# First layer's query and key rows: sent on chip into their row tiles instead of through memory

## The chip, the core and the metric

One Trainium2 chip; the kernel runs on one of its cores. The metric is the device time in microseconds (us) of one launch. Of the kernel before there are three runs: 753.59, 762.14 and 762.98 us, median 762.14 us.

## The reference, cut to what matters

Sixteen batches of 128 channels by 256 tokens go through four residual blocks. Only the first block's query and key are touched by the change:

```
def layer(x, ctx, mask, Wq, bq, Wk, bk, Wv, bv):      # 16 heads of 8 channels
    t = layernorm(x, axis=-1)
    q = Wq @ t + bq;  k = Wk @ ctx + bk;  v = Wv @ ctx + bv
    dot = q_h.T @ k_h / sqrt(8)                        # per head and batch, 256 x 256
    dot = mask * dot - (1 - mask) * 1e6
    return concat_h(v_h @ softmax(dot).T * mask)

x = x + tanh(g_xattn[0]) * layer(x, ctx, ...)          # layer 0: masked, 16 heads, projections
x = x + tanh(g_ffn[0]) * ffn0(layernorm(x))            # top half of 128 rows: 256-1024-256, gelu
x = x + tanh(g_xattn[1]) * attention1(layernorm(x), ctx, ctx)   # layer 1: 8 heads, no projections
x = x + tanh(g_ffn[1]) * ffn1(layernorm(x))            # gate, up, down 256-688-256 from a 16-entry table
```

## The kernel before, in words

The batches are worked on in eight pairs, p = 0 to 7 (512 columns each). There are 16 attention stages, (layer, pair), in the order FLOW: (0,0) (0,1) (0,2) (1,0) (0,3) (1,1) and so on. Every engine walks a list of steps that was written out ahead, `ORDER`, one list each for SP, PE, ACT, DVE and POOL. A step is a name, a pair and a part (`exp0.4.2` is the third of 16 exp steps of layer 0, pair 4), and it waits on semaphores before it works. No engine skips ahead in its list, so the list's order is what an engine does next even where something later is ready. SP issues all DMAs.

**Row tiles.** Scores need about float32 precision from a fast matmul type, so each query and key is split into a high and a low part, and a head's rows are stacked on 32 partitions: three groups of 8 rows (query: high, high, low; key: high, low, high), then two rows of ones or mask terms, then two rows of the softmax shift. Head h = 4b + g sits at partitions 32g to 32g + 31, block b of the tile `QT[0][p % 2]` or `KT[0][p % 2]`, each [128 partitions, 4 blocks, 512] (1 MB). The projection leaves heads in plain order, channel 8h + d on partition 8h + d, so that rows must move between partitions.

**How a key comes into its tile before.** PE `key0.p` (L632, two parts, out `pa<-ctx,wk`), ACT `key0b.p` (L933, bias, into the tile `khl`), POOL `splitk0.p` (L1282 the mask product, L1248 the high part, L1250 the low part). SP `storek0.p` then waits for all three and issues three stores of 256 KB to the scratch tensor `k_rows` in memory, and one of 64 KB with the two mask rows (`k_rows<-ngs`). SP `loadk0.p` waits until the four have landed and brings 1 MB back into `KT`. Queries go the same way with three stores and one load. The spare rows of the scratch tensors are filled with ones by `fixed_rows` (L496), for layer 0 with a source of 16 partitions, for layer 1 with a source of 8 partitions.

**What waits for the rows.** PE's `exp0.p` holds both the exp scores of pair p and the max scores of pair p + 1; its first part waits for the rows of pair p + 1 and for the shift rows of pair p (`shift0.p`, two sends of 32 KB from `orows` straight into `QT`, to 4 partitions each). DVE reduces the max scores (L1089), ACT does the exponentials (L957).

**What a key waits for.** `khl` is one tile for both layers: ACT's `key0b.p` waits until the stage before it in FLOW has stored its keys, and POOL's `splitk1.p` does the same. `loadc0.p` (context, and mask rows `mrA`, `mden`) waits for `reciprocals_ready` of pair p - 2, which comes from the chain out0 (outputs stored in memory), `gather0` (brought back as `Dn` and `Oc`), `invert0` (reciprocals on DVE, stored), `spread0`. So the key of pair p + 2 hangs on the outputs of pair p, and the stage exp0 of pair p + 1 hangs on that key.

**Fillers.** `lut` steps build the last block's weights from the table with 144 x 3 matmuls, spread over the first 250 us. `hold_*` steps are matmuls on the identity with no use but to keep PE active; the list has 387 of them. ACT's output buffer `OG` has two halves; `out0` for one half waits until the store of that half, two parts before, has landed.

The few lines that the sends of `shift0` consist of, the only on-chip send before the change:

```
for j, src in enumerate((chi, clo)):
    sp.dma_start(f32(QT[i][p % 2][L.KMAX + j::L.ROWS, :, :]), f32(src[0:L.H, :]))
```

Of the kernel before, what the change touches and what calls it, by code (L numbers as in the profile page):

```python
# [18 lines left out]
N = NB * T  # L19
# [80 lines left out]
def program(engine):  # L100

    for step in ORDER[engine].split():
# [9 lines left out]
        loadc0.0 loadx.0 loadx.1 storeq0.0 storek0.0 loadx.2 loadc0.1 loadq0.0 loadk0.0 loadc1.0 storeq0.1 weights.0 weights.1 storek0.1 loadk0.1  # L112
        loadq0.1 shift0.0 weights.2 weights.3 out0.0.0-1 storeq0.2 out0.0.2-3 gather0.0 invert0.0 loadc0.2 spread0.0 loadq0.2 loadx.3 storek0.2
        shift0.1 loadk0.2 storek1.0 out0.1.0-1 storeq1.0 loadk1.0 loadq1.0 out0.1.2 storeq0.3 out0.1.3 gather0.1 invert0.1 loadc0.3 spread0.1 loadq0.3
        loadx.4 storek0.3 loadk0.3 shift0.2 shift1.0 loadc1.1 storek1.1 loadk1.1 out0.2 storeq0.4 storeq1.1 out0.2.1-2 loadq1.1 out0.2.3 gather0.2
        invert0.2 loadc0.4 spread0.2 out1.0 loadq0.4 out1.0.1 loadx.5 storek0.4 gather1.0 shift0.3 invert1.0 loadk0.4 loadc1.2 spread1.0 storek1.2
        loadk1.2 out0.3.0-1 storeq0.5 storeq1.2 loadq1.2 shift1.1 out0.3.2-3 gather0.3 loadq0.5 invert0.3 loadc0.5 spread0.3 loadx.6 storek0.5
        shift0.4 loadk0.5 out1.1.0-1 gather1.1 loadc1.3 invert1.1 shift1.2 spread1.1 add3.0 storek1.3 out0.4 storeq0.6 loadk1.3 storeq1.3 out0.4.1
        loadq1.3 out0.4.2-3 gather0.4 loadq0.6 loadc0.6 invert0.4 spread0.4 loadx.7 storek0.6 shift0.5 loadk0.6 out1.2.0-1 loadc1.4 gather1.2 shift1.3
        invert1.2 spread1.2 storek1.4 add3.1 loadk1.4 storeq0.7 out0.5.0-1 storeq1.4 loadq1.4 out0.5.2-3 gather0.5 loadc0.7 invert0.5 spread0.5  # L120
        loadq0.7 storek0.7 out1.3.0-1 loadk0.7 shift0.6 gather1.3 loadc1.5 invert1.3 spread1.3 storek1.5 out0.6 add3.2 loadk1.5 shift1.4 storeq1.5
        out0.6.1 loadq1.5 shift0.7 out0.6.2-3 gather0.6 invert0.6 loadc1.6 spread0.6 out1.4.0-1 gather1.4 invert1.4 spread1.4 out0.7 shift1.5 out0.7.1
        add3.3 storek1.6 loadk1.6 out0.7.2-3 gather0.7 invert0.7 spread0.7 loadc1.7 storeq1.6 loadq1.6 storek1.7 out1.5.0-1 loadk1.7 gather1.5
# [12 lines left out]
        exp0.1.7 down2.0.4-7 exp0.1.8 spread.0.0-1 pv0.1.2-3 lut.0.105 exp0.1.9 lut.0.106-108 exp0.1.10 lut.0.109-110 exp0.1.11 lut.0.111 pv0.1.4
        exp0.1.12 lut.0.112 hold_query0.3.1 exp0.1.13 lut.0.113 pv0.1.5 exp0.1.14 lut.0.114-115 exp0.1.15 pv0.1.6-7 lut.0.116 max1.0 lut.0.117-119
        max1.0.1 lut.0.120-121 max1.0.2 lut.0.122-123 max1.0.3 lut.0.124-125 hold_query0.3.5 max1.0.4 lut.0.126-127 max1.0.5 key0.3.0-1 lut.0.128
        max1.0.6 lut.0.129-133 value0.3.0-1 lut.0.134 max1.0.7 turnmax0.2 lut.0.135-139 rank.1 lut.0.140-142 values1.0 lut.0.143 pick.1 exp0.2
        turnmax1.0 up2.1.0-3 exp0.2.1 up2.1.4-5 hold_shift1.0.2 exp0.2.2 up2.1.6-7 query0.4 exp0.2.3 pv0.2 down2.1 exp0.2.4 query0.4.1 down2.1.1  # L140
        exp0.2.5 down2.1.2 pv0.2.1 exp0.2.6 down2.1.3-4 exp0.2.7 down2.1.5-7 exp0.2.8 spread.1.0-1 pv0.2.2-3 exp0.2.9 hold_query0.4.8 hold_query0.4.1
        exp0.2.10 hold_query0.4.7 exp0.2.11 pv0.2.4 hold_query0.4.2 exp0.2.12 pv0.2.5 hold_query0.4.2 exp0.2.13 hold_query0.4.8 exp0.2.14 pv0.2.6
        hold_query0.4.1 exp0.2.15 hold_query0.4.5 pv0.2.7 exp1.0 hold_query0.4.8 hold_query0.4.3 exp1.0.1 hold_query0.4.3 max1.1 exp1.0.2
        hold_query0.4.5 max1.1.1 exp1.0.3 pv1.0 hold_query0.4.2 exp1.0.4 max1.1.2 pv1.0.1 exp1.0.5 max1.1.3 hold_query0.4.4 exp1.0.6 hold_query0.4.1
        max1.1.4 pv1.0.2 exp1.0.7 key0.4.0-1 max1.1.5 pv1.0.3 value0.4.0-1 max1.1.6 turnmax0.3 hold_mlp0.1.8 hold_mlp0.1.5 values1.1 hold_mlp0.1.8
        hold_mlp0.1.2 rank.2 max1.1.7 hold_value1.1.8 hold_value1.1.8 hold_value1.1.1 pick.2 turnmax1.1 up2.2.0-3 exp0.3 up2.2.4-5 query0.5 exp0.3.1
        query0.5.1 up2.2.6-7 exp0.3.2 pv0.3 down2.2 exp0.3.3 down2.2.1-2 pv0.3.1 exp0.3.4 down2.2.3 turn3.0 down2.2.4-5 exp0.3.5 up3.0.0-1 exp0.3.6
# [105 lines left out]
def flamingo_kernel(nc, a, out):  # L253
    with ExitStack() as ctx:
# [1087 lines left out]
```

## Time and profile before

| | |
|---|---|
| Runs | 753.59, 762.14, 762.98 us |
| The profiled execution's own time | 764.42 us |
| Its span, first to last instruction | 762.6 us |
| PE, DVE, ACT, POOL busy | 87%, 64%, 39%, 23% of the span |
| Mean granted TensorE clock | 0.953 |
| DMA | 100.53 MB, mean 132 GB/s |

All times of rows are microseconds from the start of the span. In a timeline or a chain the first number is the start, the second the duration; DMA rows of SP show the issue, and DMA rows in the chain run from the issue to the landing. L632 is the helper through which nearly all matmuls go, so groups are told apart by their tiles. In rows of windows the first two numbers are the stretch and its length, and the last two are the share of time in which the 16 DMA engines were busy and the GB/s that they moved.

### The profile page before, as it was taken

To read this page: it belongs to the slowest core of one execution; us is meant where nothing else is said; L and a number is where in the kernel's file an instruction comes from. 1 tells how busy PE (TensorE), PEld (TensorE's weight loads), DVE (VectorE), ACT (ScalarE), POOL (GpSimd) and SP (SyncE) were. 2 spreads that over 40 slices of the span, in tenths; PEclk is the share of its full clock that TensorE was granted. 3 is DMA by queue.
4 is the path that set the end of the run, shared out by engine and by line. 5 is a ranking of instruction groups with operands and counts; after the bars stand their busy time and mean duration, and the time that the engine had idled before them with its cause. 6 is when DMAs were issued, how large, how long until landed. Compare 5 with 4: busy or idle time off the path is not lost.

```text
span 762.6 us, 13260 instructions
## 1 busy us (share of the span) xinstructions
PE 666.5 (87%) x5227; PEld 403.8 (53%) x5227; DVE 486.8 (64%) x918; ACT 298.1 (39%) x404; POOL 177.3 (23%) x180
## 2 busy tenths in 40 slices
PE   4899798997888878998989899789989998989887
PEld 2454335643464564556546555556545655656555
DVE  5896458775876478766856687478746466535133
ACT  1104331641065525542554255425546642233301
POOL 3600004310243042322521143102401341401000
PEclk9999899999999999998997899988989999999999
DMA  6768535055515661655453535564141435221100
GB/s 177 257 197 220 105 92 171 2 165 176 182 58 180 190 185 48 205 170 157 138 185 117 160 96 168 174 174 139 57 146 58 154 88 164 88 85 60 43 28 15
DMA packets 63022, 100.53 MB, mean 132 GB/s; under 512 B 10464, under 2 KB 20704, under 8 KB 62960
## 3 DMA queue, kind: packets, MB, share of 16 engines
q1 hardware_dynamic: 62960, 99.68, 43.4%
q8 instruction: 42, 0.69, 0.4%
q14 instruction: 20, 0.16, 0.1%
HBM read 56.02 MB, written 42.86 MB: 130 GB/s over the span
## 4 chain that ended last, share of the span: by engine, by line
PE 52%; DVE 14%; DMA 13%; issue 11%; POOL 3%; ACT 3%; SPq 3%; POOLq 0%; DVEq 0%; ACTq 0%
PE pg L632 20%; PE pf L632 9%; PE pv L632 8%; PE mxp L632 8%; DVE mx L1089 5%; PE pa L632 3%; PE exq L632 3%; DMA Dc<-recips 2%; DMA mden<-in_mrow 2%; DMA QT<-orows 2%; ACT P L957 2%; DMA KT<-k_rows 1%; DMA k_rows<-xnf 1%; DMA QT<-q_rows 1%; DVE stat L1004 1%
## 5 line engine op out<-in xcount | busy, mean ns | idle before, releaser
L1089 DVE TENSOR_REDUCE mx<-mxp 128x4 f32<-128x1024 f32 x180 | 220.0, 1222 | 120.6 <-PE mxp L632 118.6
L957 ACT ACTIVATE P<-exq 128x1024 f32<-128x1024 f32 x188 | 192.4, 1024 | 162.3 <-PE exq L632 150.5
L632 PE MATMUL mxp<-KT,QT 26*128 26x256 f32 (+1 forms) x720 | 93.7, 338 | 46.1 <-issue 29.7
L632 PEld LDWEIGHTS mxp<-KT,QT 26*128 26x128 f32 (+1 forms) x720 | 57.2, 194 | 100.6 <-issue 51.7
L632 PE MATMUL pv<-P,V 128*16 128x256 f32 (+1 forms) x1536 | 101.8, 386 | 1.6 <-ACT P L957 1.3
L632 PE MATMUL exq<-QT,KT 28*128 28x256 f32 (+1 forms) x752 | 98.6, 341 | 2.0 <-ACT P L957 1.5
L632 PE MATMUL pg<-V,arena 128*128 128x512 bf16 (+1 forms) x288 | 72.3, 390 | 0.9 <-ACT wu L924 0.8
L632 PEld LDWEIGHTS exq<-QT,KT 28*128 28x128 f32 (+1 forms) x752 | 59.6, 194 | 24.2 <-issue 12.3
L1259 POOL TENSOR_TENSOR rstd<-rstd,mhalf 128x2 f32<-128x2 f32 x32 | 23.5, 736 | 201.2 <-DVE rstd L1011 200.8
L632 PEld LDWEIGHTS pv<-P,V 128*16 128x16 f32 (+1 forms) x1536 | 37.7, 101 | 42.7 <-issue 11.5
L632 PE MATMUL pg<-arena,wg 128*128 128x256 f32 (+1 forms) x180 | 52.6, 417 | 8.8 <-DVE arena L1224 6.5
L632 PE MATMUL pg<-wd,arena 128*128 128x256 f32 x192 | 52.8, 401 | 2.5 <-DVE arena L1224 2.5
L1220 DVE SCALAR_TENSOR_TENSOR arena<-arena,pg 128x256 f32<-128x256 f32 (+1 forms) x45 | 18.8, 418 | 55.7 <-ACT arena L991 55.0
L1282 POOL TENSOR_TENSOR khl<-khl,mrA 128x512 f32<-128x512 f32 x8 | 10.8, 1348 | 174.7 <-ACT khl L933 174.7
L632 PE MATMUL pg<-arena,wu 128*128 128x256 f32 (+1 forms) x180 | 51.0, 408 | 0.0
L632 PEld LDWEIGHTS pg<-V,arena 128*128 128x128 bf16 x288 | 27.7, 103 | 32.8 <-issue 7.6
L632 PE MATMUL pf<-xsT,w 128*128 128x128 f32 x256 | 41.7, 316 | 0.5 <-DVE zz L1190 0.3
L632 PEld LDWEIGHTS pg<-arena,wg 128*128 128x128 f32 (+1 forms) x180 | 30.0, 185 | 21.3 <-DVE arena L1224 10.6
L632 PEld LDWEIGHTS pg<-wd,arena 128*128 128x128 f32 x192 | 32.6, 190 | 14.5 <-issue 6.8
L632 PEld LDWEIGHTS pf<-xsT,w 128*128 128x128 f32 x256 | 37.0, 221 | 5.6 <-issue 1.7
L991 ACT ACTIVATE arena<-pg 128x256 f32<-128x256 f32 (+1 forms) x45 | 17.2, 382 | 53.5 <-PE pg L632 53.5
L632 PEld LDWEIGHTS pg<-arena,wu 128*128 128x128 f32 (+1 forms) x180 | 33.5, 192 | 8.7 <-issue 1.0
(123 smaller groups left out, 872.6 us busy)
## 6 DMA issues: line engine op xcount, KB each, us to landing
QT<-q_rows SPq DMA_DIRECT2D x16, 1024.0 KB, 6.2
KT<-k_rows SPq DMA_DIRECT2D x16, 1024.0 KB, 5.8
q_rows<-qhl SPq DMA_DIRECT2D x48, 256.0 KB, 4.0
k_rows<-khl SPq DMA_DIRECT2D x48, 256.0 KB
outputs<-OG SPq DMA_DIRECT2D x48, 256.0 KB, 4.5
ctx<-in_ctx SPq DMA_DIRECT2D x16, 256.0 KB, 3.2
Oc<-outputs SPq DMA_DIRECT2D x16, 256.0 KB, 3.5
Dc<-recips SPq DMA_DIRECT2D x16, 256.0 KB, 3.4
```

The costliest lines, as they stand in the source:

```text
L632: return nc.tensor.matmul(o, l, r, start=start, stop=stop, skip_group_check=True)
L957: nc.scalar.activation(P[:, u % PR:u % PR + w, :].rearrange("p u t -> p (u t)"), exp_banks(i, p, k)[:, 512 * (u % 2):512 * (u % 2) + 512 * ...
L991: nc.scalar.activation(th[0:OM[k], k % 2, :], up_bank(p, k)[0:OM[k], 0:T], ACT.Tanh, scale=0.5).then_inc(silu_tanh, 1)
L1004: nc.vector.bn_stats(stat[i][:, b, :], x[:, b, :]).then_inc(norm_steps[i], 1)
L1089: nc.vector.tensor_reduce(mx[i][:, b, :, c:c + 5:4].rearrange("p s u -> p u s"), max_banks(i, p, k)[:, :].rearrange("p (u s t) -> p u s t" ...
L1220: nc.vector.scalar_tensor_tensor(out=ga1[0:m, :], in0=th[0:m, c % 2, :], scalar=1.0, in1=up_bank(p, c)[0:m, 0:T], op0=ALU.add, op1=ALU.mul ...
L1259: nc.gpsimd.tensor_tensor(rstd[i][:, :], rstd[i][:, :], mhalf[:, :], ALU.pow).then_inc(norm_steps[i], 1)
L1282: nc.gpsimd.tensor_tensor(kf, kf, mrA[:, :], ALU.mult).then_inc(k_split[0], 1)
```

## The change

1. ACT gets a first step `weights.0`: it copies Wq and Wk, loaded into two slots of the tile `P`, into `wq` and `wk` with permuted columns, so that channel 8(4b + g) + d comes out on partition 32g + 4d + b. The bias is loaded in the same order by four DMAs instead of one. PE's first query waits for these copies.
2. For layer 0 the scratch tensors, their stores and loads are gone. `sendq0` and `sendk0` issue, for each of the three row groups and each g, one DMA from 32 partitions of `qhl` or `khl` (2 KB each) to 8 partitions of the tile (8 KB each), 64 KB. The high part goes out before the low part is made. A query takes 12 such sends, a key 12 and two of 32 KB with one mask row each, from one partition to four.
3. Rows of ones are written once per tile by `ones_rows`, four DMAs of 32 KB. Layer 1 keeps stores, loads and scratch tensors.
4. `khl` counts as free for the next stage when all 14 sends of layer 0's key have landed (before: when the four stores had). `qhl[0]` likewise.
5. All five lists are another static order, with 235 holds instead of 387. Around the sends SP's list reads, for pair 0 and pair 1: `sendq0.0.0-1 sendk0.0.0-2 loadc1.0 loadc0.1 weights.0 weights.1 loadx.2 sendk0.1 weights.2 sendk0.1.1 sendq0.1.0-1 sendk0.1.2 shift0.0`; later, for example: `out0.4.2-3 sendq0.6 gather0.4 invert0.4 loadc0.6 spread0.4 sendq0.6.1 loadx.7 sendk0.6.0-2 shift0.5` and `gather0.5 sendq0.7 invert0.5 spread0.5 loadc0.7 out1.3 sendq0.7.1 out1.3.1 sendk0.7.0-2`. In PE's list `query0.1` comes after `max0.0.2` and `key0.1` after `max0.0.6`; both stood ahead of `max0.0.0`.

```diff
-            for dst, src in ((wq, a["wqT"]), (bqk, a["bqk"]), (wk, a["wkT"]), (ident, a["ident"]), (wv, a["wvT"])):
-                sp.dma_start(dst[:, :], src).then_inc(weights_loaded, 16)
+            for dst, src in ((P[:, 0, 0:128], a["wqT"]), (P[:, 1, 0:128], a["wkT"]), (ident[:, :], a["ident"]), (wv[:, :], a["wvT"])):
+                sp.dma_start(dst, src).then_inc(weights_loaded, 16)
+            for g in range(4):
+                sp.dma_start(bqk[32 * g:32 * g + 32, :], a["bqk"].rearrange("(b g d) j -> g d b j", b=4, g=4)[g]).then_inc(weights_loaded, 16)
...
+            def ones_rows(s):
+                for dst, r in ((QT[0][s], L0.PARTS), (KT[0][s], L0.KMAX)):
+                    for j in range(2):
+                        sp.dma_start(f32(dst[r + j::L0.ROWS, :, :]), ones[0:L0.H, :]).then_inc(rows_set[0][s], 16)
...
+                elif name in ("sendq0", "sendk0"):
+                    dst, src, split, made, sent = ((QT[0], qhl[0], q_split[0], 2 * p, q_in_place[0]),
+                                                   (KT[0], khl[0], k_split[0], 3 * p + 1, k_in_place[0]))[name == "sendk0"]
+                    if k == 0 and p >= 2:
+                        sp.wait_ge(exp_scores_ready[0], L0.U // WIDE[0] * (p - 1))
+                    if k < 2:
+                        sp.wait_ge(split, made + k + 1)
+                        for j, part in enumerate((0, 0, 1) if name == "sendq0" else (0, 1, 0)):
+                            if part == k:
+                                for g in range(4):
+                                    r = L0.ROWS * g + L0.DH * j
+                                    sp.dma_start(f32(dst[p % 2][r:r + L0.DH, :, :]),
+                                                 f32(src[32 * g:32 * g + 32, part, :])).then_inc(sent[p % 2], 16)
+                    else:
+                        sp.wait_ge(mask_rows_ready, 1)
+                        for j in range(2):
+                            sp.dma_start(f32(dst[p % 2][L0.PARTS + j::L0.ROWS, :, :]),
+                                         f32(ngs[2 * p + j:2 * p + j + 1, :]).unsqueeze(1).to_broadcast([1, L0.H, N])).then_inc(sent[p % 2], 16)
...
+                if name == "weights":
+                    act.wait_ge(weights_loaded, 16 * 10)
+                    for j, w in enumerate((wq, wk)):
+                        nc.scalar.copy(w[:, :].rearrange("p (g d b) -> p g d b", g=4, d=8),
+                                       P[:, j, 0:128].rearrange("p (b g d) -> p g d b", b=4, g=4)).then_inc(weights_turned, 1)
...
                     if j == 0 and p > 0:
-                        act.wait_ge(q_stored[0], Q_STORES[0] * p)
+                        act.wait_ge(q_in_place[0][(p - 1) % 2], Q_SENT[0] * ((p + 1) // 2))
                     elif j == 1 and before:
-                        act.wait_ge(k_stored[before[0]], K_STORES[before[0]] * (before[1] + 1))
+                        act.wait_ge(*keys_left(*before))
...
                     before = stage_before(1, p)
-                    pool.wait_ge(k_stored[before[0]], K_STORES[before[0]] * (before[1] + 1))
+                    pool.wait_ge(*keys_left(*before))
```

## Rows read from the trace of the kernel before

**Rows 1.** The page: busy time by engine; and the chain by engine.
```profile
PE 666.5 (87%) x5227; PEld 403.8 (53%) x5227; DVE 486.8 (64%) x918; ACT 298.1 (39%) x404; POOL 177.3 (23%) x180
...
PE 52%; DVE 14%; DMA 13%; issue 11%; POOL 3%; ACT 3%; SPq 3%; POOLq 0%; DVEq 0%; ACTq 0%
```

**Rows 2.** DMA issues by tile: count, KB each, median us from issue to landing.
```profile
KT<-k_rows SPq DMA_DIRECT2D x16, 1024.0 KB, 5.8
q_rows<-qhl SPq DMA_DIRECT2D x48, 256.0 KB, 4.0
...
recips<-Dn SPq DMA_DIRECT2D x8, 16.0 KB, 1.4
```

**Rows 3.** Chain that ended last, 476 to 513 us: start, us, what.
```profile
485.98 4.58 DMA mden<-in_mrow
...
490.60 1.15 PE pa L632 x4
...
491.76 0.46 ACT khl L933
...
504.92 7.09 DMA QT<-orows
```

**Rows 4.** Timeline of POOL, 476 to 513 us: start, us, engine, line, operation.
```profile
492.53 1.27 POOL L1282 TENSOR_TENSOR khl<-khl,mrA 128x512 f32<-128x512 f32 x1 [25.73 <-ACT khl L933]
493.89 0.62 POOL L1248 TENSOR_SCALAR khl<-khl 128x512 fp32r<-128x512 f32 x1
```

**Rows 5.** Timeline of PE, 113 to 136 us.
```profile
115.06 1.13 PE L632 MATMUL pa<-ctx,wk 128*128 128x256 f32 x4 [0.99 <-DMA mden<-in_mrow]
...
134.19 0.38 PE L632 MATMUL mxp<-KT,QT 26*128 26x256 f32 x2
```

**Rows 6.** Windows: start:end, us, busy per engine, PEclk, DMA share, GB/s.
```profile
57.00:59.00 2.00, 2.00 (x11) 0.92 (x10) 1.66 (x7) 0.59 (x1) 0.00 (x0) 1.00 1.05 407
...
80.00:85.00 5.00, 3.49 (x36) 1.36 (x34) 3.15 (x6) 2.30 (x3) 1.89 (x2) 1.00 0.46 49
85.00:88.00 3.00, 0.28 (x4) 0.28 (x4) 0.00 (x0) 0.00 (x0) 0.00 (x0) 0.72 0.47 55
88.00:90.00 2.00, 2.00 (x9) 0.66 (x10) 1.66 (x4) 1.50 (x2) 0.00 (x0) 0.50 0.44 74
425.50:427.50 2.00, 2.00 (x11) 1.10 (x11) 1.96 (x9) 1.07 (x2) 0.00 (x0) 1.00 0.15 31
501.00:503.50 2.50, 2.50 (x29) 1.20 (x27) 1.54 (x5) 1.17 (x2) 0.00 (x0) 1.00 0.11 27
```

**Rows 7.** Timeline of SP's DMA issues, 66 to 126 us.
```profile
66.92 1.13 SPq L496 DMA_DIRECT2D q_rows<-xnf  x1
...
76.03 14.23 SPq L593 DMA_DIRECT2D outputs<-OG  x2
```

**Rows 8.** Timeline of SP's DMA issues, 0 to 65 us.
```profile
15.47 1.88 SPq L553 DMA_DIRECT2D q_rows<-qhl  x3
```

**Rows 9.** Chain that ended last, 0 to 90 us.
```profile
26.24 11.29 DMA KT<-k_rows
...
83.49 4.23 issue
```

**Rows 10.** Timeline of POOL, 10 to 64 us.
```profile
12.89 0.63 POOL L1248 TENSOR_SCALAR qhl<-qhl 128x512 fp32r<-128x512 f32 x1 [7.15 <-ACT qhl L933]
...
17.15 0.73 POOL L1248 TENSOR_SCALAR khl<-khl 128x512 fp32r<-128x512 f32 x1
```

**Rows 11.** Timeline of PE, 0 to 90 us.
```profile
10.00 2.08 PE L632 MATMUL pa<-xn,wq 128*128 128x256 f32 x4 [10.00 <-DMA gts<-in_gts]
...
37.57 0.39 PE L632 MATMUL mxp<-KT,QT 26*128 26x256 f32 x2 [1.05 <-DMA KT<-k_rows]
...
56.36 0.60 PE L768 MATMUL pa<-ident,mx 128*16 128x128 f32 x4 [0.47 <-DVE mx L1089]
...
62.95 0.38 PE L632 MATMUL mxp<-KT,QT 26*128 26x256 f32 x2 [1.67 <-DMA QT<-q_rows]
```

More of the change, by code:

```diff
@@ L111 @@
     "sp": """
[L112 to L123, printed above, removed]
@@ new lines @@
+        sendk0.1.2 shift0.0 out0.0 weights.3 out0.0.1-3 gather0.0 invert0.0 loadc0.2 spread0.0 sendq0.2.0-1 loadx.3 sendk0.2.0-2 shift0.1 out0.1
+        storek1.0 loadk1.0 out0.1.1 storeq1.0 loadq1.0 out0.1.2-3 gather0.1 invert0.1 loadc0.3 spread0.1 sendq0.3 sendk0.3 sendq0.3.1 sendk0.3.1
+        loadx.4 shift0.2 sendk0.3.2 loadc1.1 storek1.1 out0.2 shift1.0 loadk1.1 out0.2.1-2 storeq1.1 out0.2.3 gather0.2 loadq1.1 invert0.2 loadc0.4
+        spread0.2 sendq0.4 loadx.5 sendk0.4.0-1 sendq0.4.1 shift0.3 sendk0.4.2 out1.0.0-1 gather1.0 invert1.0 spread1.0 loadc1.2 out0.3 shift1.1
@@ new lines @@
+        storek1.2 loadk1.2 out0.3.1-2 sendq0.5 out0.3.3 gather0.3 storeq1.2 invert0.3 loadc0.5 spread0.3 loadq1.2 loadx.6 sendk0.5 shift0.4
+        sendk0.5.1-2 out1.1 loadc1.3 out1.1.1 sendq0.5.1 gather1.1 invert1.1 storek1.3 spread1.1 loadk1.3 add3.0 out0.4 storeq1.3 out0.4.1 shift1.2
+        loadq1.3 out0.4.2-3 sendq0.6 gather0.4 invert0.4 loadc0.6 spread0.4 sendq0.6.1 loadx.7 sendk0.6.0-2 shift0.5 out1.2.0-1 gather1.2 loadc1.4
+        invert1.2 spread1.2 out0.5 shift1.3 storek1.4 add3.1 loadk1.4 out0.5.1 storeq1.4 out0.5.2-3 loadq1.4 gather0.5 sendq0.7 invert0.5 spread0.5
@@ new lines @@
+        loadc0.7 out1.3 sendq0.7.1 out1.3.1 sendk0.7.0-2 shift0.6 gather1.3 invert1.3 loadc1.5 add3.2 spread1.3 storek1.5 out0.6 loadk1.5 shift1.4
+        out0.6.1 storeq1.5 out0.6.2 loadq1.5 shift0.7 out0.6.3 gather0.6 loadc1.6 invert0.6 out1.4 spread0.6 out1.4.1 gather1.4 storek1.6 invert1.4
+        spread1.4 out0.7 shift1.5 add3.3 out0.7.1-3 loadk1.6 gather0.7 invert0.7 spread0.7 storeq1.6 loadq1.6 out1.5.0-1 loadc1.7 gather1.5 invert1.5
+        spread1.5 add3.4 storek1.7 loadk1.7 shift1.6 storeq1.7 loadq1.7 out1.6.0-1 gather1.6 invert1.6 spread1.6 shift1.7 add3.5 out1.7.0-1 gather1.7
@@ L509, in _ @@
             sp.wait_ge(ones_set, 1)
-            fixed_rows(0, 0)
+            ones_rows(0)
             def step(name, p, k):
@@ new lines, in step @@
+                elif name in ("sendq0", "sendk0"):
[16 more added lines that the diff above has]
+                                         f32(ngs[2 * p + j:2 * p + j + 1, :]).unsqueeze(1).to_broadcast([1, L0.H, N])).then_inc(sent[p % 2], 16)
+                elif name in ("storeq1", "storek1"):
+                    dst, src, split, stored_rows, parts = ((q_rows, qhl[1], q_split[1], q_stored[1], (0, 0, 1)),
+                                                           (k_rows, khl[1], k_split[1], k_stored[1], (0, 1, 0)))[name == "storek1"]
+                    sp.wait_ge(split, 2 * (p + 1))
+                    if p >= 2:
+                        sp.wait_ge((q_in_place, k_in_place)[name == "storek1"][1][p % 2], 16 * (p // 2))
+                    for j, part in enumerate(parts):
+                        sp.dma_start(dst[1][p % 2][:, L1.DH * j:L1.DH * j + L1.DH, :], f32(src[:, part, :])).then_inc(stored_rows, 16)
+                elif name in ("loadq1", "loadk1"):
+                    dst, src, stored_rows, sent = ((QT[1], q_rows[1], q_stored[1], q_in_place[1]),
+                                                   (KT[1], k_rows[1], k_stored[1], k_in_place[1]))[name == "loadk1"]
+                    sp.wait_ge(stored_rows, STORES * (p + 1))
+                    sp.wait_ge(rows_set[1][p % 2], 32)
+                    if p >= 2:
+                        sp.wait_ge(exp_scores_ready[1], L1.U // WIDE[1] * (p - 1))
+                    sp.dma_start(f32(dst[p % 2][:, :, :]), src[p % 2].rearrange("(b g) r n -> (g r) b n", b=4)).then_inc(sent[p % 2], 16)
@@ L1272, in step @@
                     else:
-                        for set_rows in rows_set[0] + rows_set[1]:
-                            pool.wait_ge(set_rows, 32)
+                        for i in range(2):
+                            for set_rows in rows_set[i]:
+                                pool.wait_ge(set_rows, (64, 32)[i])
                     scale(3, x3, xnf1, p)
```

319 lines of the change are left out of this document (146 added, 173 removed).

## The prediction

> **What bounds the kernel now.** Read the busy line first: PE is at 87% [rows 1]. It is not a plain PE bound, as 387 of its matmuls are holds, so the chain of waits comes next: PE makes up 52% of it, DMA 13% [rows 1]. Then follow the chain into a boundary between stages, here 476 to 513 us [rows 3]. The mask load lands after 4.58 us and starts key0.7, ACT adds the bias, POOL makes the parts, and after stores, load and shift rows exp0.6 starts as the last DMA lands, at 504.92 + 7.09 = 512.0. From the end of the key matmul, 490.60 + 1.15, that is 20.3 us. The first of the six such boundaries has 115.06 + 1.13 to 134.19, 18.0 us [rows 5]. So the way of a key into its tile is on the path at each of them, and the change is aimed at the right place: the high part is ready at 493.89 + 0.62 = 494.5 [rows 4], the rows are in place 17.5 us later. What replaces these 17.5 us decides.
>
> **What one send costs.** The trace has no DMA to 8 partitions. Issue: three issues take 1.88 us [rows 8], 0.63 each. Data, from below: at 407 GB/s, the rate with all 16 engines from 57 to 59 us [rows 6], 64 KB take 0.16 us, so a send would cost its issue. From above: `fixed_rows` for layer 1 issues four DMAs of 256 KB whose source is 8 partitions, the last two from 66.92 us on [rows 7]. From 80 to 85 us they alone run, at a DMA share of 0.46 and 49 GB/s [rows 6]. A share of 0.46 is 7.4 of 16 engines, each at 6.6 GB/s instead of 24. Eight engines are used, and they take turns at what 8 partitions can give. A source of two partitions gives 27 GB/s at a share of 0.11, or two engines (501 to 503.5 us, the mask rows) [rows 6]. These are reads. On the write side there are the shift rows, to 4 partitions: from 425.5 to 427.5 us, together with a mask store, 31 GB/s at a share of 0.15, 13 GB/s per engine, again half speed and less [rows 6]. The send has 8 partitions as destination and 8 as its outermost size, and the nearest row is therefore the 49 GB/s: 65,536 / 49 = 1.3 us each, one behind the other, whatever the issue costs. A query takes 12 x 1.3 = 15.6 us. A key takes 15.6 us and two mask sends with one partition as source, 64 KB at 27 GB/s, 2.4 us.
> The Trainium skill (SBUF — State Buffer, Door 1: The DMA port swizzle) says that a group of partitions shares a DMA port of 27.2 GB/s, for writes too, and 8 neighbouring ones reach two; by that a send would take 1.2 us. The sum below would be 17 us less. The trace agrees for reads, 49 GB/s.
>
> **The sum, part by part.**
> *Removed.* Per pair seven stores and two loads, 3.6 MB; the median load lands after 5.8 us, the store after 4.0 [rows 2]. The bytes are worth nothing by themselves: what counts is the 17.5 us.
> *Key path.* From the high part: 1.4 us, what the smallest DMA takes from issue to landing [rows 2], 15.6 and 2.4: 19.4 us against 17.5, so +2 at each of six boundaries, +12.
> *Query sends ahead of the chain.* In the new SP list `sendq0.6` stands before `gather0.4`, and `sendq0.7` between `gather0.5` and `invert0.5`. The first eight sends fill half of the DMA engines for 10.4 us. Gather, reciprocals and the context load need all 16 and come after them, and key0 hangs on these. In the lists for pairs 2 to 4 the query's sends stand directly ahead of the key's instead. Of the 10.4 us some 4 pass while the chain waits on DVE and SP anyway (estimate), so +6 at each of six, +36. That a slow DMA holds up what is queued behind it shows already: behind the 49 GB/s DMAs the stores of `outputs<-OG` keep SP from 76.03 for 14.23 us [rows 7], PE stands still for 4.23 us [rows 9], and the clock goes to 0.50 [rows 6].
> *Start.* Before, PE begins at 10.00, the query's high part is ready at 13.5 [rows 10, 11], the key's at 17.9 [rows 10]. Three more bias issues (1.4 us at 0.47, bounded by 0.63 each) and two small ACT copies (estimate 0.6) give +2. Query sends run from 15.5 + 1.4 to 32.5, the key's follow to 48.1, masks to 50.5; max0.0 started at 37.57 when the load, issued at 26.24, had landed after 11.29 [rows 9, 11]: +13. The sixteen max parts take 56.36 - 37.57 = 18.8 us, 1.17 each. `key0.1` now follows the seventh of them and waits for `khl`: 50.5 + 8.2, then 3.9 to the high part as from 490.60 to 494.5 [rows 3, 4], is 62.6. Eight sends (with 1.4) to 74.4, the router's weights, 1.3 MB at 407 GB/s, 3 us, four sends, twelve for the query, masks and shift rows: 77.4 + 5.2 + 15.6 + 2.4 + 1 = 102. Before, exp0.0 started at 62.95 [rows 11]. That is +39; I take +38.
> *SP's issues.* 17 more per pair, 10.7 us at 0.63. They cost nothing by themselves, since a pair has (512.0 - 62.95) / 6 = 74.8 us and SP waits in most of it; if the sends were not limited by their data this would be the price (rival A).
> *POOL.* The same splits. `splitk1` now waits for all sends of a key; held at nothing since POOL idles 25.73 us before its key work [rows 4]; without that cover see rival C.
> *Order and holds.* 152 fewer holds fill waits that are longer now: nothing. After exp0.7 no row is sent: nothing.
> Sum: 12 + 36 + 38 = 86 us. The profiled execution took 764.4 us (span 762.6), 2.3 above the median of the runs. 764 + 86 = **850 us**.
>
> **Rivals.**
> *A, the sends cost their issue, faster.* It decides if 8 partitions can be written at over 100 GB/s, 0.63 us per send. For it: the write side is shown only for 4 partitions. Key path 1.4 + 14 x 0.5 = 8.4 against 17.5, -9; the query issues ahead of the chain +4; six times -5. At the start 26 issues from 15.5 us end at 30, -7.5. Together -37, of which PE at 87% lets some five sixths come through: **733 us**. The Trainium skill (DMA: Bandwidth & Descriptors, Anatomy of one DMA) fits a DMA as 2.0 us plus bytes over 436 GB/s; that makes 0.15 us of data per send and speaks for this rival, and the 49 GB/s of the trace against it.
> *B, the sends are slow but run where nothing waits.* If the query's sends slip into the stretch between exp0's start and its last value product, and the start is covered by lut work, the +12 remains, less holds that were in the way: **770 us**. Against it: pair 1's query matmul stands behind max0.0.2, so nothing can be early there.
> *C, POOL becomes the gate.* `splitk1.3` stands right behind `splitk0.5` and holds POOL for the 19 us until the sends have landed; the gelu parts behind it come late and PE waits in down2. It decides once the 25.73 us are used up; 3 us at each of five boundaries on top: **865 us**.
> *D, nothing changes.* The sends overlap and the old chain (context load, 4.58 us) still ends last: 764 us.
>
> **Numbers.** The sum 0.68, C 0.08, A 0.15, B 0.06, D 0.03. The likeliest case alone spans 792 (key path +12, start +13 and a little) to 888 (10 per boundary more than nothing hidden, +22, and seven stretches at half clock like 88 to 90 us, 2 us each). To hold 8 in 10 it takes in C and B: 768 to 888; A and D (0.18) are left out. Over 2% slower (about what a measurement can tell here) 0.77, within 2% 0.08, over 2% faster 0.15.
>
> **What would show it.** Right: a DMA share near 0.5 with some 50 GB/s in windows with sends; key matmul to exp0 over 24 us; max0.0 near 50 us, exp0.0 near 100; SP's sends stretched beyond 0.63 us each; PE's clock lower. Wrong: over 100 GB/s while only sends run, and max0.0 at 30 us. It would also fail if the query's sends are done long before gather, since 36 of the 86 us are theirs, or if lut work after exp0.0 takes up the late start.

## The result and the profile after

| | before | changed |
|---|---|---|
| Median (range) | 760.08 us (753.59 to 762.98) | **851.41 us** (840.62 to 859.38) |
| Ratio, 95% interval | | 1.1154 [1.1062, 1.1246] |
| Profiled execution, span | 764.42, 762.6 us | 849.11, 847.3 us |
| Mean granted TensorE clock | 0.953 | 0.889 |
| DMA | 100.53 MB | 82.96 MB |

The change costs 91 us, 12%, though it moves a sixth fewer bytes and PE has no more work than before. The stages below are those of the two profiled executions and add up to 84 of the 85 us between their spans, not to 91. The profiled execution of e6 further down was a slow one (751.06 us, median 740.86), so e7's stages stand for it.

Three lines of the changed kernel's page answer to [rows 1]: busy time by engine, the chain by engine, and the chain by engine and line.

```profile
PE 666.4 (79%) x5075; PEld 401.7 (47%) x5075; DVE 475.9 (56%) x918; ACT 298.5 (35%) x406; POOL 181.1 (21%) x180
...
PE 37%; DMA 17%; SPq 14%; issue 12%; DVE 11%; POOL 5%; ACT 3%; POOLq 0%; DVEq 0%; ACTq 0%
PE pg L645 15%; SPq L572 11%; PE mxp L645 6%; PE pv L645 6%; PE pf L645 5%; DVE mx L1110 5%; DMA KT<-ngs 3%; DMA QT<-orows 3%; DMA Dc<-recips 3%; DMA Dn<-outputs 2%; DMA outputs<-OG 2%; PE exq L645 2%; DMA recips<-Dn 2%; PE pa L645 2%; ACT P L978 2%
```

PE is busy for the same 666 us, with 152 holds fewer and at a lower mean clock (0.889 instead of 0.953), in a longer span. Of the chain it has 37% instead of 52%. What is new there is SPq, SP issuing DMAs: 14% instead of 3%, and 11% are L572, the sends. The start shows how. The timeline of SP, 15 to 50 us:

```profile
15.91 8.52 SPq L572 DMA_DIRECT2D QT<-qhl  x12
24.91 8.46 SPq L572 DMA_DIRECT2D KT<-khl  x12
33.41 1.18 SPq L577 DMA_DIRECT2D KT<-ngs  x2
```

Twelve issues take 8.52 us, 0.71 each. The last row ends at 34.6, but the last mask send lands only at 46.2, as the chain shows (start, us, what):

```profile
34.00 0.04 issue
34.05 12.11 DMA KT<-ngs
46.20 0.58 PE mxp L645 x2
```

The 12.11 us are a queue of data: the DMA engines haven't yet moved what SP has already issued. From the issue of the first send to this landing 30.3 us pass. The windows of the changed kernel say at what rate the queue drains (stretch, length, busy time of each engine, clock, DMA share, GB/s):

```profile
17.00:24.00 7.00, 6.54 (x40) 3.90 (x41) 6.59 (x17) 0.89 (x2) 6.91 (x3) 1.00 0.47 70
30.00:35.00 5.00, 0.00 (x0) 0.00 (x0) 0.00 (x0) 0.00 (x0) 0.88 (x1) 0.50 0.55 65
38.00:45.00 7.00, 0.00 (x0) 0.00 (x0) 0.00 (x0) 0.00 (x0) 0.00 (x0) 0.50 0.99 94
72.00:86.00 14.00, 1.26 (x6) 0.39 (x4) 1.17 (x7) 0.00 (x0) 3.15 (x3) 0.66 0.60 83
```

Half the DMA engines are busy and move 65 to 70 GB/s, so a send's 64 KB take about 1.0 us, longer than its issue (0.71). The third window isn't of sends alone: the loads of context and masks, issued from 34.6 us on, share the queue with what is left of them. PE does nothing from 30 to 35 and from 38 to 45 us, with a granted clock of 0.50, which is 1.2 GHz, and works 1.26 of the 14 us from 72 on. These are its two waits in this stretch:

```profile
46.20 0.58 PE L645 MATMUL mxp<-KT,QT 26*128 26x256 f32 x2 [20.13 <-DMA KT<-ngs]
...
90.05 0.58 PE L645 MATMUL mxp<-KT,QT 26*128 26x256 f32 x2 [16.80 <-DMA QT<-orows]
```

The first is max0.0, at 37.57 before, the second exp0.0, at 62.95 before [rows 11].

In the table E is the start of exp0.p. The stretch from one E to the next is cut at the last value product of the pair (pv) and at the end of the key matmul of pair p + 2 (key), and the parts are means over the six boundaries, numbered 0 to 5; all from the timelines of PE. E6 and E7 are the starts of exp0.6 and exp0.7, and the last column ends with PE's last matmul.

| kernel | exp0.0 | exp0.6 - exp0.0 | pv to key | key to E | E6 to E7 | E7 to end |
|---|---|---|---|---|---|---|
| before | 63.0 | 449.1 | 16.7 | 18.7 | 61.9 | 185.3 |
| changed | 90.1 | 499.8 | 18.8 | 25.0 | 66.7 | 186.6 |
| difference | +27 | +51 | +2.1 | +6.3 | +4.8 | +1.3 |

From E to the last value product it is 39.5 us before and 39.5 after, on the mean of the six. So the loss is at the start and between the last value product and the next exp, most of it behind the key matmul.

### The profile page after: what moved, and what is told of

Read it like the earlier page. It is cut to its first block, busy times and chain, and to the rows that moved or that the text cites. A ratio compares the mean times of both kernels' runs of the same rounds, so it can differ in the third digit from the quotient of the medians.

```text
span 847.3 us, 13077 instructions
## 1 busy us (share of the span) xinstructions
PE 666.4 (79%) x5075; PEld 401.7 (47%) x5075; DVE 475.9 (56%) x918; ACT 298.5 (35%) x406; POOL 181.1 (21%) x180
## 2 busy tenths in 40 slices
DMA packets 54990, 82.96 MB, mean 98 GB/s; under 512 B 11008, under 2 KB 21248, under 8 KB 54928
## 4 chain that ended last, share of the span: by engine, by line
PE 37%; DMA 17%; SPq 14%; issue 12%; DVE 11%; POOL 5%; ACT 3%; POOLq 0%; DVEq 0%; ACTq 0%
PE pg L645 15%; SPq L572 11%; PE mxp L645 6%; PE pv L645 6%; PE pf L645 5%; DVE mx L1110 5%; DMA KT<-ngs 3%; DMA QT<-orows 3%; DMA Dc<-recips 3%; DMA Dn<-outputs 2%; DMA outputs<-OG 2%; PE exq L645 2%; DMA recips<-Dn 2%; PE pa L645 2%; ACT P L978 2%
## 5 line engine op out<-in xcount | busy, mean ns | idle before, releaser
L645 PE MATMUL mxp<-KT,QT 26*128 26x256 f32 (+1 forms) x720 | 97.5, 350 | 116.9 <-DMA KT<-ngs 40.0
L645 PE MATMUL exq<-QT,KT 28*128 28x256 f32 (+1 forms) x752 | 102.2, 350 | 10.0 <-ACT P L978 9.3
L645 PE MATMUL pv<-P,V 128*16 128x256 f32 (+1 forms) x1536 | 104.4, 396 | 0.8 <-ACT P L978 0.7
L645 PEld LDWEIGHTS exq<-QT,KT 28*128 28x128 f32 (+1 forms) x752 | 62.1, 201 | 32.7 <-ACT P L978 19.5
L645 PE MATMUL pg<-V,arena 128*128 128x512 bf16 (+1 forms) x288 | 68.7, 377 | 2.0 <-DVE V L1076 1.7
L645 PE MATMUL pg<-arena,wg 128*128 128x256 f32 (+1 forms) x180 | 56.8, 444 | 7.6 <-DVE arena L1245 6.9
L1241 DVE SCALAR_TENSOR_TENSOR arena<-arena,pg 128x256 f32<-128x256 f32 (+1 forms) x45 | 18.8, 417 | 71.2 <-ACT arena L1012 70.8
L645 PEld LDWEIGHTS pv<-P,V 128*16 128x16 f32 (+1 forms) x1536 | 38.9, 103 | 41.9 <-issue 10.4
L645 PE MATMUL pg<-wd,arena 128*128 128x256 f32 x192 | 56.7, 429 | 1.6 <-DVE arena L1245 1.6
L1012 ACT ACTIVATE arena<-pg 128x256 f32<-128x256 f32 (+1 forms) x45 | 17.2, 383 | 74.6 <-PE pg L645 74.6
L645 PEld LDWEIGHTS pg<-wd,arena 128*128 128x128 f32 x192 | 35.3, 204 | 16.1 <-issue 9.3
L645 PEld LDWEIGHTS pg<-arena,wg 128*128 128x128 f32 (+1 forms) x180 | 32.5, 200 | 20.9 <-DVE arena L1245 10.9
L645 PEld LDWEIGHTS pg<-arena,wu 128*128 128x128 f32 (+1 forms) x180 | 34.9, 199 | 10.4 <-issue 3.1
L645 PE MATMUL pg<-x,arena 128*128 128x512 bf16 (+1 forms) x144 | 37.6, 386 | 0.5 <-DVE x L1076 0.5
```

The lines of the kernel that those rows point to most:

```text
L645: return nc.tensor.matmul(o, l, r, start=start, stop=stop, skip_group_check=True)
L1012: nc.scalar.activation(th[0:OM[k], k % 2, :], up_bank(p, k)[0:OM[k], 0:T], ACT.Tanh, scale=0.5).then_inc(silu_tanh, 1)
L1241: nc.vector.scalar_tensor_tensor(out=ga1[0:m, :], in0=th[0:m, c % 2, :], scalar=1.0, in1=up_bank(p, c)[0:m, 0:T], op0=ALU.add, op1=ALU.mul ...
```

## The experiments

Kernels run together share their runs of the kernel before. Its medians were 762.2 us (first four), 762.3 (next four) and 758.5 (last four). The first theory was that the data of the sends is the cost, since neighbouring partitions are slow to write to. The rivals were the number of issues, and the new lists.

**e1, rows three apart.** The same sends, but row d of group j at 32g + 3d + j.

```diff
-                                    r = L0.ROWS * g + L0.DH * j
-                                    sp.dma_start(f32(dst[p % 2][r:r + L0.DH, :, :]),
+                                    r = L0.ROWS * g + j
+                                    sp.dma_start(f32(dst[p % 2][r:r + 3 * L0.DH - 2:3, :, :]),
```

> The changed kernel with one slice different: the eight rows of a part go to every third partition of a head's 24 (r = 32g + j, step 3) instead of to eight neighbouring ones. Bytes, number of DMAs, order and waits are the same, and queries and keys are permuted alike, so scores are the same. Theory (the sends are held up by where they write): in the stretch with nothing but sends the rate rises from some 63 GB/s to the issue's pace, 64 KB per 0.7 us, 90 GB/s or more; max0.0 starts near 37 us instead of 46, exp0.0 near 76 instead of 90, the six boundaries are 3 to 5 us shorter each: 800 to 812 us in all. Rival (the static order or the number of DMAs makes the time): no change from the changed kernel, 845 to 855 us.

Measured: 804.83 us (802.45 to 814.17), ratio to before 1.0676 [1.0526, 1.0827], 47 us below the changed kernel. The expected range was met. The windows of e1 for the first two stretches above:

```profile
17.00:24.00 7.00, 6.27 (x37) 3.48 (x37) 5.75 (x14) 1.71 (x3) 6.82 (x4) 1.00 0.25 94
30.00:35.00 5.00, 0.00 (x0) 0.00 (x0) 0.00 (x0) 0.00 (x0) 0.49 (x1) 0.61 0.24 84
```

More GB/s for half the DMA share: 94 / (0.25 x 16) = 24 GB/s per busy engine, against 70 / (0.47 x 16) = 9 in the changed kernel (estimates from the two windows). So the same bytes, issues and list are faster as soon as the eight rows aren't neighbours. The DMAs now wait for SP, which still needs 8.5 us for twelve issues. max0.0 starts at 37.3 and exp0.0 at 75.2, so 15 of the 47 us are from the start.

**e2, the order alone.** The kernel before, through memory, with the changed kernel's lists; each send step stores its part, the last of a tile also loads it.

> The new five lists alone: rows of layer 0 go through memory as in the kernel before (three stores, one load, at the places of the new send steps, so that SP waits there for the stores to land), projections in plain order. Theory (the sends make the loss): clearly below 850 us, about 775 to 800, as the list was made for other moments and SP is held some 5 us per tile. Rival (the order makes the loss): 840 us or more.

Measured: 811.15 us (803.33 to 820.82), ratio 1.0702 [1.0528, 1.0877], between what the theory and what the rival gave. It says little: here SP itself waits for the stores to land before it issues the load, so it prices a list written for sends on a way that waits, not the list in the changed kernel.

**e3, sends under the old lists**, and **e4**, the same with the rows three apart. The query's sends stand where the load stood, the key's where the stores stood.

> The sends as in the change (eight neighbouring partitions), but the five lists of the kernel before: query sends where the load stood, key sends where the stores stood. Theory: the sends cost their 12.6 us per tile here too, rows of pair 0 in place at 46 us or later, each boundary 3 to 8 us longer than before: 800 to 840 us. Rival (order): back to 755 to 775 us.

> The old lists with sends to every third partition. Theory: faster than the sends to neighbouring partitions in the same lists by 20 to 35 us, and near the kernel before, 755 to 790 us, since the key's way is then 1.4 + 14 x 0.7 = 11 us against 17.5 but 26 issues per pair stand in SP's queue. Rival: same as with neighbouring partitions.

Measured: e3 838.22 us (833.25 to 847.97), ratio 1.1055 [1.0834, 1.1276], within its range; e4 798.89 (794.66 to 805.28), ratio 1.0582 [1.0443, 1.072]. By these medians the new lists cost 13 us with slow sends and 6 with fast ones, though the intervals overlap each time. e4 missed its range: neither order nor slow data is left in it, and it is still 37 us slower than before. That left the issues.

**e5, three sends.** If a head's rows lie at 32g + 4d + j, the 32 rows of a row group j over all heads have one stride, and 128 source partitions go to them in one DMA of 256 KB. A query takes 3 sends, a key 5. Spare rows lie at 32g + 3, 7, .. 31 and take seven sends per pair of tiles at the start; the shift's high row at 31 is left out of the max, its low row at 27 stays in, with the value of an earlier pair (an offset per query, which softmax cancels).

```diff
-                                for g in range(4):
-                                    r = L0.ROWS * g + L0.DH * j
-                                    sp.dma_start(f32(dst[p % 2][r:r + L0.DH, :, :]),
-                                                 f32(src[32 * g:32 * g + 32, part, :])).then_inc(sent[p % 2], 16)
+                                sp.dma_start(f32(dst[p % 2][j::4, :, :]), f32(src[:, part, :])).then_inc(sent[p % 2], 16)
```

> The changed kernel with its lists, but a head's rows lie at 32g + 4d + j instead of 32g + 8j + d, so that the 32 rows of a group have one stride and a group goes out as one send of 256 KB from 128 partitions to 32: 3 sends per query and 5 per key instead of 12 and 14. The spare rows lie at 32g + 3, 7, .. 31 and are filled by seven sends per pair of tiles at the start; max scores contract over 31 rows, exp scores over 32. Bytes and order are unchanged. Theory (what is left after the rows were spread, 805 us, is mostly SP's 0.71 us per issue, 26 to a pair): the key's way from matmul to exp0 falls from 19 to 21 us to about 12, the query's sends ahead of the chain cost nothing any more, exp0.0 starts near 62: some 740 us, 725 to 765. Rival (the list is at fault, issues are not): 785 to 805.

**e6** is e5 under the old lists, **e7** is e6 with the rows of ones of layer 1's scratch tensors written from 128 partitions.

```diff
-                                 ones[0:L.H, :].unsqueeze(1).to_broadcast([L.H, L.ROWS - L.PARTS, N])).then_inc(rows_set[i][s], 16)
+                                 ones[:, :]).then_inc(rows_set[i][s], 16)
```

> The same three-send layout under the lists of the kernel before (sends in the places of the stores). Theory (issues): against the 799 us of the spread rows under the same lists, the start gains about 14 us (20 issues fewer before exp0.0) and each of six boundaries 6 to 7 (nine issues fewer on the key's way, 0.71 each): 735 us, 720 to 760, below the kernel before. Rival (the tail of each boundary is set by something else, as the shift rows or the context load): 775 to 799.

> As the one before it, and the rows of ones of layer 1's scratch tensors are written from 128 partitions instead of 8 (the four DMAs of 256 KB that moved 49 GB/s and kept the stores of outputs waiting near 67 to 90 us). Theory: these four take under 4 us together instead of 20, PE's standstill of 4.23 us there goes, 3 to 6 us less than the run before it. Rival (others wait there anyway): no difference within 1.5 us.

Measured: e5 749.02 us (744.39 to 755.66), ratio 0.9844 [0.9765, 0.9923]. e6 740.86 (738.66 to 751.06), ratio 0.9747 [0.9674, 0.9821]; its query sends stand in the loads' places, where the expectation speaks of the stores' for all. **e7 739.93 (733.94 to 744.75), ratio 0.9741 [0.9663, 0.9819], 111 us below the changed kernel and faster than the one before.** From e4 to e6 58 us went. SP's rows in e7, the first key's sends and the shift rows ahead of exp0.5:

```profile
19.82 1.99 SPq L571 DMA_DIRECT2D KT<-khl  x3
...
412.35 1.24 SPq L599 DMA_DIRECT2D QT<-orows  x2
```

And its windows, while the key's sends run and from the end of key0.7 to exp0.5:

```profile
21.00:23.00 2.00, 2.00 (x9) 0.76 (x7) 2.00 (x6) 0.00 (x0) 0.26 (x1) 1.00 0.97 364
...
403.70:419.30 15.60, 15.34 (x109) 10.12 (x108) 14.25 (x43) 4.65 (x7) 5.22 (x5) 1.00 0.43 131
```

All 16 engines move 364 GB/s. A send of 256 KB takes 0.66 us to issue, no more than one of 64 KB. At the boundary the shift rows are issued by 413.6, and PE works 15.34 of the 15.60 us up to exp0.5 at 419.3: the way of the key is no longer what ends it. e7 and e6 can't be told apart, so the 3 to 6 us expected from the rows of ones aren't shown here (see e12).

**e8, query sends moved.** The changed kernel with `sendq0` of pairs 5 to 7 behind `spread0` and `loadc0` in SP's list, and `sendq0.5.1` ahead of `out1.1`:

```diff
-... out0.4.2-3 sendq0.6 gather0.4 invert0.4 loadc0.6 spread0.4 sendq0.6.1 ...
+... out0.4.2-3 gather0.4 invert0.4 loadc0.6 spread0.4 sendq0.6.0-1 ...
-... gather0.5 sendq0.7 invert0.5 spread0.5 loadc0.7 out1.3 sendq0.7.1 ...
+... gather0.5 invert0.5 spread0.5 loadc0.7 sendq0.7 out1.3 sendq0.7.1 ...
```

> The changed kernel, sends to 8 neighbouring partitions as they are, but in SP's list the high part's query sends of pairs 5, 6 and 7 stand behind spread0 and loadc0 instead of ahead of gather0 or invert0, and the last query sends of pair 5 ahead of out1.1 instead of behind it. Theory (the prediction's: query sends ahead of the chain cost some 6 us per boundary): value product to key end falls at boundaries 3 to 5 from 20, 19, 27 to about 15 each, and the 33 us from key to exp0.4 to about 25: 830 us, 822 to 838. Rival (the time is the data's and only changes its place: the sends then stand ahead of the key's): 845 to 855.

Measured: 849.52 us (842.66 to 855.18), ratio 1.1184 [1.1083, 1.1284], not to be told from the changed kernel's 851. At boundaries 3 to 5 pv to key fell from 20.3, 19.3, 26.7 to 17.5, 17.9, 22.1 us, 9 us of the 21 expected, and key to E rose by 4.3 us at boundary 4. At boundary 3 key to E is 33.4 us, where the changed kernel has 33.3. The time falls in the rival's range; that the data of these sends costs the same in another place is shown for about half of the 9 us.

**e9**, the lists of e8 with the layout of e7:

> Three sends per query (rows at 32g + 4d + j), the changed kernel's lists with the query sends of pairs 5 to 7 moved behind the chain of outputs, and rows of ones of layer 1 written from 128 partitions. Against the three sends under the changed lists as they stand (749 us). Theory (with fast sends a boundary is set by the list; the 24.8 us from key to exp0.4 come from the last query sends of pair 5 behind out1.1): 6 to 10 us less, 740, 734 to 745, no better than the 740 under the lists of the kernel before. Rival (the lists are level once the sends are fast, and PE's work sets the pace): 745 to 752.

Measured: 747.43 us (742.31 to 750.61), ratio 0.9858 [0.9814, 0.9903], against e5's 749.0. The rival holds. Key to exp0.4 is 26.0 us here (24.8 in e5, 33.3 in the changed kernel, 15.2 in e7) although the sends were moved, so the cause given for it in the expectation, the query sends behind out1.1, was wrong. It goes with the list, and it is PE's own list that does it. In the new list all eight parts of max1.2 and four of exp1.1 stand between key0.5 and exp0.4, in the list of before three and two. The windows from the end of key0.5 to exp0.4 show it, for the kernel before, e5 and the changed kernel:

```profile
338.09:356.15 18.06, 15.17 (x119) 10.33 (x120) 13.77 (x38) 6.32 (x10) 7.01 (x7) 0.99 0.50 150
...
327.11:351.93 24.82, 23.59 (x185) 16.52 (x183) 20.10 (x47) 8.22 (x13) 7.99 (x9) 0.96 0.40 135
...
385.73:419.07 33.34, 23.39 (x183) 16.37 (x182) 19.72 (x46) 8.23 (x13) 8.83 (x9) 0.91 0.51 99
```

PE has 15.2 us of work there before and 23.4 to 23.6 under the new list. In e5 it fills nearly the whole stretch; in the changed kernel PE stands still for 10 us besides.

**e10 and e11, only the number of sends.** e6 with each send cut into four, or two.

```diff
-                                sp.dma_start(f32(dst[p % 2][j::4, :, :]), f32(src[:, part, :])).then_inc(sent[p % 2], 16)
+                                for g in range(0, 128, 32):     # e11: 64
+                                    sp.dma_start(f32(dst[p % 2][g + j:g + 32:4, :, :]), f32(src[g:g + 32, part, :])).then_inc(sent[p % 2], 16)
```

> The three-send layout under the lists of the kernel before (741 us), each send cut into four by head group, 64 KB to 8 partitions four apart: 12 sends per query and 14 per key, the same bytes and rows. Theory (what is left once neighbouring partitions are avoided is the number of issues): 797 us, 788 to 806, as with the rows three apart under the same lists. Rival (the gain came from the size of a transfer or the layout, not from the number of issues, or SP has time to spare): 741 to 765.

> As the run before it, each send cut in two: 6 sends per query and 8 per key, 128 KB to 16 partitions four apart. Theory: six issues more per pair than with three sends, 0.7 us each; PE's work covers the first few us of a boundary, so less than a third of the 56 us between three and twelve sends: 750 us, 744 to 762. Rival (linear in the number of issues): 758 to 762; rival (none of it is issues): 741.

Measured: e10 803.2 us (795.57 to 803.65, and one execution of 1793.9 us, which the ratio leaves out), ratio 1.0568 [1.0504, 1.0632]; e11 752.7 (746.9 to 758.37), ratio 0.9921 [0.9882, 0.996]. Both fall in their ranges. e10 and e4 have the same lists and the same number of sends, differ in the row layout, and their medians are 4 us apart, so the layout as such gives nothing. The kernels of this table have the same bytes, rows and lists (the stages of the first row are e7's):

| sends per query | issues per pair with masks and shift | us | exp0.0 | exp0.6 - exp0.0 |
|---|---|---|---|---|
| 3 (e6, e7) | 10 | 740.9 | 61.8 | 429.2 |
| 6 (e11) | 16 | 752.7 | 67.2 | 429.8 |
| 12 (e10) | 28 | 803.2 | 75.4 | 475.4 |

From 3 to 6 only the start grows in these profiles, by 5 us of the 12 between the medians; the boundaries had the time. From 6 to 12 the boundaries take 46 us more, 7.6 each, and 12 issues at 0.71 are 8.5 us. e10's chain, 283 to 291 us, shows it, a piece of the 24 sends from 276 to 296 us (start, us, what), during which the DMA engines are busy for only 0.32 of the time. The chains by engine say the same, e10's first and then e11's:

```profile
283.15 0.67 SPq L572
283.85 0.67 SPq L572
284.56 0.67 SPq L572
285.27 0.44 SPq L607
285.75 0.43 SPq L492
286.30 0.67 SPq L572
```

```profile
PE 42%; SPq 19%; DVE 14%; issue 10%; DMA 9%; ACT 4%; POOL 2%; POOLq 0%; DVEq 0%; ACTq 0%
```

```profile
PE 51%; DVE 19%; issue 11%; DMA 6%; SPq 4%; ACT 4%; POOL 3%; POOLq 0%; DVEq 0%; ACTq 0%
```

**e12**, the kernel before with e7's edit of the rows of ones (both layers):

> The kernel before, with the rows of ones of its scratch tensors written from 128 partitions instead of 16 (layer 0) and 8 (layer 1). Theory: the 20 us of transfers at 49 GB/s near 67 to 87 us shrink to under 5, PE's standstill of 4.23 us there goes: 757 us, 753 to 760. Rival (other waits take its place): 761 to 763.

Measured: 754.07 us (748.46 to 758.14), ratio 0.9941 [0.9906, 0.9975]. The 20 us transfers at 49 GB/s [rows 6, 7] cost the kernel before 4.5 us, as their standstill of 4.23 us said [rows 9].

## Why the prediction was right, and where it was not

850 us were predicted and 851 measured. That slow sends on two paths make the loss was right; that the total came out to 1 us was luck. Every large term was too big, and costs that the prediction put at nothing made up for them.

**The send's data (term over-sized).** Predicted 49 GB/s and 1.3 us, from a source of 8 partitions. Measured 65 GB/s and 1.0 us. The choice between ends 0.16 and 1.3 was right: e1 took away that a send's rows are neighbours, and nothing else, and 47 us went. The Trainium skill (SBUF — State Buffer, Door 1: The DMA port swizzle) gives a reason: four neighbouring partitions share a port, and a port moves some 27 GB/s. By that rule eight neighbouring partitions take 54 GB/s and a send 1.2 us (an estimate from the page's figure); the trace lies above it, at 65 GB/s, and agrees that spacing the rows helps.

**The start (right in kind, +27 instead of +38).** max0.0 at 46.2 instead of 50.5 and exp0.0 at 90.1 instead of 102, the sends' data again, 30.3 us from the first issue to the last landing where 35 were predicted. The later start of PE was right, 11.9 us for 12.

**The key path (+2 at each boundary, nearly nothing where it stands alone).** Key to E, boundary by boundary, from the timelines of PE:

| | 0 | 1 | 2 | 3 | 4 | 5 |
|---|---|---|---|---|---|---|
| before | 18.0 | 19.3 | 17.7 | 18.1 | 18.8 | 20.3 |
| changed | 23.9 | 29.3 | 23.2 | 33.3 | 20.1 | 20.1 |
| e1, rows apart | 19.6 | 21.4 | 20.0 | 25.6 | 17.1 | 17.2 |
| e5, three sends | 15.1 | 17.9 | 16.2 | 24.8 | 10.8 | 10.4 |

At boundaries 4 and 5 the last query sends have been issued 4.6 and 5.5 us before the key's first. There key to E is 20.1 us, against some 20.7 predicted, but that is only +1.3 and -0.2 against the kernel before. From the high part to the rows in place 16.9 and 17.3 us pass, where 19.4 were predicted and 17.5 stood before: the send's data again, 1.0 us and not 1.3.

**Query sends (+36 in six stretches ahead of the chain, the step that failed).** The +36 were charged to the stretch ahead of the key, pv to key, at all six boundaries. That stretch grew by 2.1 us per boundary, 12.5 in all, and not through the sends: e5 has the same lists and sends that are issued in 2 us, and its mean is 18.6 where the changed kernel has 18.8. What the query sends cost shows behind the key matmul. At boundaries 0 to 3, where the list puts them beside the key's sends, key to E grew by 37 us in all, 29 beyond the key's own +2 each. Of the 29, 8 are PE's list at boundary 3 (23.4 us of work where there were 15.2). And e1, in which only the data became fast, takes 4.3, 7.9, 3.2 and 7.7 us off boundaries 0 to 3 but only 3.0 and 2.9 off boundaries 4 and 5, so that some 11 us are the data of the query sends (estimate, 23.1 - 4 x 3). How the other 10 divide between the issues of the query sends and the list isn't shown. So 11 to 21 us stood where 36 were predicted, the lists and the issues made up the rest, and 12 + 36 = 48 came near the 51 measured only as a sum. The mechanism, that what is queued behind slow sends lands late, does show, in the chain of the changed kernel from 404 to 419 us:

```profile
404.81 1.14 SPq L633
405.95 0.04 issue
406.00 8.33 DMA outputs<-OG
...
414.72 4.37 DMA Dn<-outputs
```

A store of outputs, issued at 406.0 behind twelve sends of a key and its four mask and shift rows, lands after 8.33 us (the median of these stores is 4.2), and gather1.1 waits for it.

**SP's issues (nothing predicted).** In the changed kernel alone this holds in a sense: the data of a send takes longer than its issue, so the issues hide behind it. But they set what is left once the data is fast. e1 to e5 is 56 us, e10 to e11 50. So rival A failed too: in e1 the writes no longer set the pace (94 GB/s with a quarter of the engines), and the time was 805 us, not 733. It put 0.5 us on an issue, where it is 0.71, and counted the query's issues as nearly free; e10's chain has them and the key's in one row. One sign named for being right, sends stretched beyond 0.63 us each by their data, tells nothing: twelve issues take 8.52 us in the changed kernel and 8.52 in e1.

**Order and holds (nothing predicted).** 6 to 13 us (e4 to e1, e6 to e5, e3 to the changed kernel). Each of these differences is near the spread of its runs, but they and e7 to e9 (7.5 us) have the same sign. The lists as a whole cost less than single stretches under them, since what stands later in one stretch is gone from another.

**POOL (nothing predicted, right).** From E to pv it is 39.5 us in both on the mean of six, though 3.5 us more at boundary 5, so rival C, 3 us at each of five, fell. Rivals B and D had put the time at 770 and 764 us. **After exp0.7** (nothing predicted) +1.3. From E6 to E7 the +4.8 stay open: no key is sent there, and it is 60.9 in e5.

**The range.** The parts named for its upper end, 850 + 22 + 14, make 886 and not 888; nothing hangs on it.

**The account.** From 851 us down: neighbouring partitions 47 (e1), issues 56 (e5), lists 8 (e6), giving 741, and against that the way through memory costs 19 to 21 (760 or 762 before). These are differences of medians, of different sets of runs, and the 8 us of the lists are the least certain. The idea of the change is worth some 20 us; its row layout cost 102 and its lists 8.

Rows of 32g + 4d + j under new lists planned for them weren't tried, nor a key tile for each layer.

## What to carry to other kernels

Bytes saved say little: count the DMAs that one queue must issue one behind the other on the way to the next stage, times the 0.7 us that an issue takes here, and look at which partitions each one reaches. Choose the layout so that one DMA has a single stride over all 128 partitions; row orders inside a contraction are free, if both operands have the same. A cost can sit wholly behind another (issues behind slow data), so test the second after the first is taken away, and judge each term of a sum by an experiment of its own, for a right sum can hide two wrong terms.

## What the hardware showed that was not expected

- An issue of SP takes 0.67 us and 0.04 between two for a send, whether of 64 KB (x12, 8.52 us) or 256 KB (x3, 1.99 us), but in the changed kernel 0.38 to 0.47 for a load of x, 0.34 for `wu` and 0.43 for `wd`. What makes the difference wasn't tested.
- POOL's high part of the first key, 0.62 us elsewhere, took 5.70 us in the changed kernel, and in e1 the low part of the same key 6.5. Timeline of POOL, then all of that kind (min/median/max ns), changed kernel:

```profile
19.18 5.70 POOL L1269 TENSOR_SCALAR khl<-khl 128x512 fp32r<-128x512 f32 x1
...
L1269 POOL TENSOR_SCALAR khl<-khl x8: 620/625/5696, 19.2 to 571.9; 128x512 fp32r<-128x512 f32 x8
```

DVE was busy 6.59 of the 7 us from 17 to 24. In the kernel before it was as busy (6.97 of the same 7 us), but the comparison doesn't clear it: there POOL had finished this key at 19.35, before DVE's products with the identity (`arena<-ident,pieces`) went on at 21.01, while in the changed kernel four of these fall between 19.30 and 24.39, inside POOL's 5.70 us. Whether they hold POOL up wasn't tested; the cause is open. It costs 0.5 us at most in the changed kernel, since SP issues the query's sends until 24.4 and the key's from 24.9.
